# Order of work inside a head group: an output copy, an output sum and an input normalisation moved

### Which function is being tuned?

```python
# layer 0 (its feed-forward part runs inside the steady state)
z = xn @ ternary(W_syn).T                       # 1024 hidden values per token
thresh = top_k(z, 102)[-1]                      # per token
out = where(z >= thresh, relu(z), 0) @ ternary(W_out).T
x1 = x + L0_attn(xn) + layernorm(xn + out)
# layer 1, xn = layernorm(x1), 16 heads, DK 128, M 64
q, k = rope(xn @ Wq.T), rope(xn @ Wk.T); v = xn @ Wv.T; s = xn @ Ws1.T @ Ws2.T
z = cumlogsumexp(s)                             # over tokens
ok = exp(-z) * (tril(q @ k.T * scale) @ exp(s)) # 64 slots per head
W2 = tril((softmax(ok) * exp(-z)) @ exp(s).T)
o = W2 @ v
attn = (rmsnorm(o) * silu(xn @ Wg.T)) @ Wo.T
ffn = (silu(xn @ gate.T) * (xn @ up.T)) @ down.T
return x1 + attn + ffn
```

### What does the change do?

ScalarE: the copy to `o_sb` of group g-1 stands in front of the four exponentials of group g instead of behind them. VectorE, at g = 1: the two sums that finish the output of tile i-1 stand in front of the gate's product (L1634) instead of behind it. VectorE, at g = 0: the normalisation of the layer-0 input of tile i+2 stands behind the first product of the activation (L1566) instead of in front of the mask of the scores.

```diff
@@ ScalarE, step
                     copy(ogT.rearrange("p s n -> p (s n)"), bank[:, 3, :].bitcast(F16)).then_inc(c_ogT, 1)
+                if prv and not after(i):
+                    unit(act, p_o, i, g - 1)
+                    unit(act, g_osg, i, g - 2)
+                    unit(act, c_o, i, g - 2, 5, 5)
+                    copy(o_sb, bank[:, 6:8, 256:512]).then_inc(c_o, 1)
                 if now:
                     unit(act, v_soft, i, g, 2, N_SOFT)
...
                         act.activation(x, x, ACT.Exp, ...).then_inc(c_soft, 1)
                 if isinstance(i, int) and i == 0 and g == 0:
                     wo_high(5, 6, 7)
-                if prv and not after(i):
-                    unit(act, p_o, i, g - 1)
-                    unit(act, g_osg, i, g - 2)
-                    unit(act, c_o, i, g - 2, 5, 5)
-                    copy(o_sb, bank[:, 6:8, 256:512]).then_inc(c_o, 1)
@@ VectorE, step
-                if g == 0 and tile2:
-                    l0_xn(i + 2)
                 if now:
                     unit(dve, p_a, i, g)
...
                         stt(f, f, 1.0, bank[0:r, b, lo:lo + w], ALU.add, ALU.mult).then_inc(v_f, 1)
+                if g == 0 and tile2:
+                    l0_xn(i + 2)
                 if g == 3 and tile1:
                     x_low(i + 1)
...
                 some(2)
-                if nxt:
-                    unit(dve, c_th, i, g + 1)
-                    r = sg[(g + 1) % GROUPS]
-                    stt(r, r, 1.0, bank[:, 7, :], ALU.add, ALU.mult).then_inc(v_sg, 1)
                 if g == 1 and has_before(i):
                     reached(dve, p_wo, i, GROUPS, 0)
...
                     stt(o_fin[:], bank[:, 2, 0:D], sum_down, o_fin[:], ALU.mult, ALU.add).then_inc(v_fin, 1)
+                if nxt:
+                    unit(dve, c_th, i, g + 1)
+                    r = sg[(g + 1) % GROUPS]
+                    stt(r, r, 1.0, bank[:, 7, :], ALU.add, ALU.mult).then_inc(v_sg, 1)
                 if g == 1 and tile1:
                     l0_hlow(i + 1)
```

### What did one profiled run look like?

The page is one execution under the profiler, slowest core; times in us unless marked ns, Lnnn a source line. Parts: engine busy times, 40 slices in busy tenths (PEclk is TensorE's granted clock), DMA queues, the critical chain, the costliest instruction groups (busy, mean ns, idle before and its releaser), DMA issues.

```text
span 1386.5 us, 29934 instructions
## 1 busy us (share of the span) xinstructions
PE 1306.3 (94%) x10284; PEld 954.1 (69%) x10284; DVE 1226.7 (88%) x1844; ACT 664.3 (48%) x1932; POOL 816.6 (59%) x914
## 2 busy tenths in 40 slices
PE   5787889999999999999999999999999999999997
PEld 2333457777777777777777667777777777777776
DVE  7899989989899999999898999899998989898453
ACT  4367644445444445444454444454544444444544
POOL 4004846665656657566656566675756665656764
PEclk9999999999999999999999999999999999999999
DMA  9260000000000000000000000000000000000000
GB/s 313 92 217 0 8 1 9 1 13 1 11 0 4 8 4 8 4 8 0 11 1 13 1 5 9 6 8 4 8 0 11 0 11 0 4 5 5 1 5 5
DMA packets 20941, 28.20 MB, mean 20 GB/s; under 512 B 2854, under 2 KB 18906, under 8 KB 19852
## 3 DMA queue, kind: packets, MB, share of 16 engines
q1 hardware_dynamic: 20876, 27.36, 5.9%
HBM read 23.16 MB, written 4.19 MB: 20 GB/s over the span
## 4 chain that ended last, share of the span: by engine, by line
PE 61%; DVE 20%; issue 9%; POOL 6%; ACT 3%; DMA 0%; DVEq 0%; POOLq 0%; SPq 0%; ACTq 0%
PE bank L537 53%; DVE zbuf L1225 4%; DVE top L1228 3%; PE bank L706 3%; DVE arena L1495 2%; PE bank L728 1%; PE bank L838 1%; DVE arena L1241 1%; DVE arena L1344 1%; DVE norm L1257 1%; POOL arena L1800 1%; PE bank L733 1%; DVE w_f L1415 1%; POOL norm L1688 1%; POOL norm L1686 1%
## 5 line engine op out<-in xcount | busy, mean ns | idle before, releaser
L926 ACT ACTIVATE arena<-bank 128x512 f32<-128x512 f32 (+3 forms) x400 | 230.6, 610 | 405.2 <-PE bank L838 297.4
L537 PE MATMUL bank<-arena 128*128 128x128 f32 (+3 forms) x2944 | 371.9, 283 | 3.6 <-DVE arena L1529 2.3
L537 PE MATMUL bank<-w_f,x_f 128*128 128x512 f16 x1536 | 356.5, 381 | 4.8 <-DVE arena L1566 2.2
L537 PEld LDWEIGHTS bank<-arena 128*128 128x128 f32 (+2 forms) x2944 | 315.0, 183 | 30.1 <-issue 5.8
L1228 DVE MAX8 top<-zbuf 128x8 f32<-128x1024 f32 x208 | 254.0, 1221 | 10.3 <-issue 0.3
L537 PEld LDWEIGHTS bank<-w_f,x_f 128*128 128x128 f16 x1536 | 145.5, 98 | 168.0 <-ACT arena L926 8.2
L1225 DVE MATCH_REPLACE8 zbuf<-top,zbuf 128x1024 f32<-128x1024 f32 x192 | 232.1, 1209 | 0.6 <-issue 0.3
L1785 POOL TENSOR_TENSOR arena<-arena 128x512 f32<-128x512 f32 x64 | 81.5, 1274 | 184.1 <-DVE arena L1495 184.1
L1534 DVE RECIPROCAL arena<-csum 128x256 f32<-128x256 f32 x64 | 111.3, 1739 | 0.0
L1166 ACT ACTIVATE arena<-arena,small 128x64 f32<-128x64 f32 x256 | 85.5, 336 | 42.8 <-DVE small L1599 42.8
L1763 POOL TENSOR_SCALAR small<-small 128x4 f32<-128x4 f32 x64 | 12.4, 194 | 148.8 <-ACT arena L1121 147.5
(11 more groups left out here) (247 smaller groups left out, 2427.5 us busy)
## 6 DMA issues: line engine op xcount, KB each, us to landing
wo<-in_u SPq DMA_DIRECT2D x4, 512.0 KB, 5.5
x_in<-in_u SPq DMA_DIRECT2D x16, 128.0 KB, 2.0
w_f<-in_wqT SPq DMA_DIRECT2D x2, 1024.0 KB, 5.9
w_f<-in_wvT SPq DMA_DIRECT2D x2, 1024.0 KB, 9.9
arena<-in_wkT SPq DMA_DIRECT2D x2, 1024.0 KB, 4.7
xy_scratch<-wo SPq DMA_DIRECT2D x4, 512.0 KB, 10.5
wo<-in_woT SPq DMA_DIRECT2D x1, 2048.0 KB, 8.3
xy_in<-xy_scratch SPq DMA_DIRECT2D x16, 128.0 KB, 2.0
```

The costliest lines, as they stand in the source:

```text
L537: return pe.matmul(o, lhsT, rhs, start=start, stop=stop)
L926: return act.activation(o, i_, ACT.Copy, scale=scale)
```

### What were the times without the change?

| what | value |
|---|---|
| time, median of 3 runs | 1390.88 us (1390.24 to 1390.91) |
| the profiled execution's own time | 1388.25 us |
| its span in the trace | 1386.5 us |
| PE busy | 1306.3 us, 94% |
| DVE busy | 1226.7 us, 88% |
| POOL busy | 816.6 us, 59% |
| ACT busy | 664.3 us, 48% |
| PE busy between 300 and 1300 us | 984.46 us of 1000 |
| mean granted clock of TensorE | 0.991 |

### Did it help?

New time over old: 0.9924, so faster.

| | before | after |
|---|---|---|
| time, median | 1390.29 us (5 runs, 1388.32 to 1390.91) | 1379.54 us (5 runs, 1378.31 to 1381.05) |
| ratio, 95% interval | | 0.9924 [0.991, 0.9939] |
| profiled execution: own time, span | 1388.25, 1386.5 us | 1379.48, 1377.7 us |
| PE busy, 300 to 1300 us | 984.46 us | 988.24 us |
| step g = 0, 1, 2, 3 of a usual tile | 20.38, 20.66, 15.72, 19.41 us | 20.18, 20.10, 15.71, 19.37 us |

The kernel became faster by 10.75 us, about twice what was forecast. The last line of the table is the distance from the first transpose of q and k on TensorE (L706, the first work of a step) to that of the next step, as the median over the tiles. Over all tiles the steps g = 0 became shorter by 4.93 us, g = 1 by 5.99, g = 2 by 0.20 and g = 3 by 0.40: 11.5 us in all.

A forecast was written before the change was run, and what follows sets the result against it. TensorE, busy 984 of 1000 us, was taken to bound the kernel, so only its stalls count. 15 tiles of 0.40 us are 6.0, plus 1, is 7 us, cut to 5: 1386.0 us, range 1382.5 to 1390.5.

The forecast's parts named there:

- the third: VectorE, g = 0: normalisation behind the activation's product frees that product 0.97 us earlier; TensorE's loads waited twice, 1.9 us; counted 1 us.
- The output sums: VectorE, g = 1: two sums, about 1.0 us, fill the tanh wait; layer-0 output on TensorE starts earlier, 0.27 us per tile.
- The copy: ScalarE's copy to o_sb ahead of the exponentials: TensorE's gate projection at g = 1 stops waiting, 0.13 us per tile back.
- The absorption: At g = 2 the chain through VectorE and GpSimd absorbs some of the 7 us gain, so 5 us were taken.
- The feared way to a slower kernel: Sums don't fit before the tanh; gate's product up to 0.5 us later, TensorE waits in 15 tiles: 1398 us.

### Why was the prediction right in direction and half the size?

The kernel became faster by 10.75 us (1390.29 to 1379.54 us, ratio 0.9924 [0.991, 0.9939]); 5 us, 1386.0 us, were forecast, with a range from 1382.5 us, and the time lies below it. That TensorE, busy for 984 of 1000 us, bounds the kernel was right: the savings traced below all show as shorter stalls of TensorE.

**The main cause** is the move of the layer-0 normalisation. At its old place VectorE started it 0.22 us after GpSimd had started a product over 512 columns (L1770), and it took 0.97 us; at the new place it takes 0.40 us. Moved alone it brought 5.9 us (1389.5 to 1383.65 us, 0.9955 [0.9938, 0.9972]), more than half of the whole. It is the time beside GpSimd, not the order: placed still in front of the activation's product but behind that of GpSimd, it brought as much (0.9955), and with every instruction at its old place and the GpSimd product left out it took 0.40 us and the steps g = 0 and g = 1 (the first two of a tile's four steps, 20.38 and 20.66 us before) fell to 20.18 and 20.37 us, as with the move alone. With 0.55 us of other work given to VectorE behind the moved normalisation, 1.1 us of gain were left. The Trainium skill, SBUF — State Buffer, section "Who interferes with whom", says that `tensor_scalar`, where its operands allow it, can run in a mode that takes the port pair shared with GpSimd, and that whichever of the two engines issues first keeps the pair for its whole instruction while the other fully blocks. The traces agree: GpSimd's product ran from 631.06 to 632.10 us, and the normalisation, started at 631.28, ended at 632.25, 0.15 us later; and with that product left out, where the normalisation started 0.10 us ahead of GpSimd's cast, the cast took 0.76 us in place of 0.61 and the normalisation its 0.40.

**The step that failed** was the third, the worth of the normalisation's move. It took the row's 0.97 us as a cost that only changes its place, asked only how often TensorE's loads waited for the activation's product, found 1.9 us in two waits and counted 1 us. The move alone brought 5.9 us. Two things were missed. First, a wait that matters is not in the list: in a usual tile the product ended at 636.03 us and the projection began at 636.09, so TensorE was only kept from loading its weights ahead; that cost 0.16 us per tile. Second, VectorE became shorter by 0.57 us per tile. At the end of g = 0 the rotation (VectorE's products for the rotary embedding of q and k) started before when VectorE was free, 0.55 us behind the end of TensorE's projection; after, it starts 0.23 us behind it. The end of g = 0 needs VectorE sooner as well: with the saved time spent again, only 0.11 of the 0.20 us of g = 0 stayed. Through GpSimd's chain behind the rotation the transposes of the softmax at g = 1 came 0.21 us earlier, and the projection at g = 1 lost 0.10 us of its stall. Over all steps of the trace the move gives 6.5 us in place of the 1 counted.

**The output sums** were to fill VectorE's wait for the tanh and free the operand of the layer-0 output sooner: right, and the size too. VectorE's wait fell from 15.0 to 2.2 us, the sixteen matmuls of the layer-0 output from 2.16 to 1.91 us; 0.27 us per tile were counted and 0.25 came. Alone the sums brought 3.6 us (0.9973 [0.9961, 0.9984]), where 15 times 0.27 are 4.1.

**The copy** to `o_sb`, in front of the exponentials, was to free TensorE's projection at g = 1: right. This projection went from 2.88 to 2.75 us, the 0.13 us that were counted; the later exponentials of g = 0 and g = 3 delayed these steps by no more than 0.02 us at the median. Alone it brought 1.3 us (0.9988 [0.9979, 0.9998]), where 15 times 0.13 are 2.0. It shares 0.10 us per tile with the normalisation's move, which by itself already takes this projection to 2.78 us: at g = 1 the three parts alone bring 0.28, 0.25 and 0.12 us, together 0.56. The times are too coarse to show this, as the three parts alone bring 5.9, 3.6 and 1.3 us and together 10.75.

**The absorption** of 2 us at g = 2 that took the sum from 7 to 5 us was a guess, and a second miss: g = 2 took 15.72 us before and 15.71 after. There the rotation waits for TensorE's projection (0.52 us before, 0.51 after, in the same tile), and the chain behind it moves along with TensorE. The feared way to a slower kernel, in which the sums hold up the gate's product, did not come either: after the change they end at 658.93 us and the tanh at 659.10.

### What carries over to other kernels?

Where an instruction takes more than twice as long as its like elsewhere in the trace, here 0.97 against a shortest 0.395 us on the same line, look for what runs beside it on the other engine, and price a move by both durations. On a TensorE that is nearly always busy the list of waits gives a lower bound: compare the lengths and distances of like groups of matmuls, since a release that comes just in time can still cost the load ahead, here 0.16 us per tile. Ask of an engine that gets shorter which of its next starts is set by itself; there the saving reaches the others.

### What did the runs show of the hardware?

A VectorE tensor-scalar instruction over 128x256 float32 takes 0.40 us alone and 0.97 us when it starts 0.22 us behind a GpSimd tensor-tensor instruction of 1.04 us; GpSimd's did not become longer (1.04 us with and without it beside). What it loses depends on what is left of GpSimd's instruction: it ended 0.15 to 0.16 us behind GpSimd's in thirteen tiles, whether it had started 0.22 or 0.38 us behind its start, and took 0.40 us where only 0.13 us of GpSimd's were left. With the order turned, the tensor-scalar 0.10 us ahead, it kept its 0.40 us, and GpSimd's cast took 0.76 us in place of 0.61. A VectorE tensor-tensor product over 128x512 that reads PSUM and SBUF, started at the same point beside the same GpSimd product, takes 0.67 us, as it does elsewhere. So in this kernel it mattered which VectorE instruction stood beside GpSimd's, and which of the two started first.
